# A full-height fourth transposition, and 176 instead of 256 moving columns in two groups of attention matmuls

**Trace summary.** The page is one execution under the profiler, slowest core; times in us unless marked ns, Lnnn a source line. Parts: engine busy times, 40 slices in busy tenths (PEclk is TensorE's granted clock), DMA queues, the critical chain, the costliest instruction groups (busy, mean ns, idle before and its releaser), DMA issues.

```text
span 425.5 us, 8573 instructions
## 1 busy us (share of the span) xinstructions
PE 404.1 (95%) x2812; PEld 364.7 (86%) x2812; DVE 259.8 (61%) x808; ACT 200.8 (47%) x540; POOL 189.3 (44%) x282
## 2 busy tenths in 40 slices
PE   3299999999999999999999999999999899999996
PEld 3157989898989889898989898988989779999996
DVE  2784666666666566666566666565676758763532
ACT  1146555554455455545555445545556343432430
POOL 0538753355245535532553354255525444713240
PEclk9999999999999999999999999999999969999999
DMA  7700014100300030002003010300010000000001
GB/s 235 248 1 2 1 27 161 51 27 0 113 0 25 0 111 0 25 8 103 25 0 99 12 25 0 111 0 25 0 39 0 1 2 2 2 1 26 25 2 51
DMA packets 7344, 16.82 MB, mean 40 GB/s; under 512 B 916, under 2 KB 2204, under 8 KB 7196
## 3 DMA queue, kind: packets, MB, share of 16 engines
q1 hardware_dynamic: 6336, 13.64, 10.1%
q10 hardware_dynamic: 988, 2.92, 1.9%
HBM read 15.50 MB, written 1.06 MB: 39 GB/s over the span
## 4 chain that ended last, share of the span: by engine, by line
PE 89%; DVE 6%; DMA 2%; ACT 1%; issue 1%; SPq 0%; DVEq 0%; ACTq 0%
PE bank L191 29%; PE bank L193 25%; PE bank L192 25%; PE bank L488 3%; DMA x_sb<-in_x 2%; PE bank L485 2%; PE bank L487 2%; PE bank L486 2%; PE bank L410 1%; DVE root L786 1%; PE bank L428 1%; DVE acc L796 1%; DVE root L784 1%; DVE root L785 1%; DVE stats L764 0%
## 5 line engine op out<-in xcount | busy, mean ns | idle before, releaser
L675 ACT ACTIVATE prob<-prob,nmax 128x176 f32<-128x176 f32 (+1 forms) x128 | 59.9, 469 | 90.6 <-DVE nmax L848 90.6
L277 POOL TENSOR_TENSOR prob<-prob,rinv 128x176 f32<-128x176 f32 x64 | 30.7, 480 | 151.7 <-DVE rinv L856 151.7
L862 DVE TENSOR_TENSOR pT_lo<-bank,pT_hi 128x432 fp32r<-128x432 f32 x64 | 38.9, 608 | 40.7 <-ACT pT_hi L681 40.7
L191 PE MATMUL bank<-hT_hi,wqk_hi 128*128 128x512 f32 x128 | 52.5, 410 | 0.0
L681 ACT ACTIVATE pT_hi<-bank 128x432 fp32r<-128x432 f32 x64 | 33.8, 529 | 35.4 <-PE bank L488 35.4
L193 PE MATMUL bank<-hT_hi,wqk_lo 128*128 128x512 f32 x128 | 50.3, 393 | 0.0
L836 DVE TENSOR_TENSOR qkT_lo<-bank,qkT_hi 128x512 fp32r<-128x512 f32 x64 | 43.7, 685 | 10.7 <-ACT qkT_hi L668 10.7
L192 PE MATMUL bank<-hT_lo,wqk_hi 128*128 128x512 f32 x128 | 50.1, 392 | 0.0
L668 ACT ACTIVATE qkT_hi<-bank 128x512 fp32r<-128x512 f32 x64 | 38.1, 595 | 14.3 <-PE bank L193 14.3
L848 DVE CUSTOM_DVE_ANT_0 prob<-bank,mask_sb 128x176 f32<-128x176 f32 (+1 forms) x128 | 43.7, 379 | 0.1
L856 DVE RECIPROCAL rinv<-rsum 128x2 f32<-128x2 f32 x64 | 10.6, 166 | 46.8 <-ACT prob L675 46.6
(11 more groups left out here) (115 smaller groups left out, 1216.9 us busy)
## 6 DMA issues: line engine op xcount, KB each, us to landing
wqk_raw<-in_wattn SPq DMA_DIRECT2D x8, 512.0 KB, 5.2
wffn_raw<-in_wffn SPq DMA_DIRECT2D x8, 384.0 KB, 3.3
wv_raw<-in_wattn SPq DMA_DIRECT2D x8, 256.0 KB, 5.3
wo_raw<-in_wattn SPq DMA_DIRECT2D x8, 256.0 KB, 2.7
wmod_sb<-in_wmod ACTq DMA_DIRECT2D x1, 1024.0 KB, 12.7
gates_bc<-gates_scratch ACTq DMA_DIRECT2D x1, 1024.0 KB, 4.6
out<-acc SPq DMA_DIRECT2D x8, 128.0 KB, 2.0
wmod_sb<-in_wmod ACTq DMA_DIRECT2D x1, 512.0 KB, 6.1
```

The lines of the kernel that those rows point to most:

```text
L191: pe.matmul(psum, a_hi, b_hi, start=first, stop=False)
L277: pool.tensor_tensor(prob[:, r, 0, 0:REACH], prob[:, r, 0, 0:REACH], rinv[:, r, 0:1].broadcast_to([P, REACH]), ALU.mult)
L675: act.activation(p, p, ACT.Exp, bias=nmax[:, i % 2, t:t + 1], scale=-1.0, accum_out=rsum[:, i % 2, t:t + 1]).then_inc(exp_done, 1)
L862: dve.tensor_tensor(lo, pT_bank[:, 0:S + REACH], f(hi), ALU.subtract).then_inc(pT_lo, 1)
```

**Timings so far.**

- median of 3 runs: 427.32 us
- lowest and highest run: 426.25 and 427.65 us
- span of the profiled execution: 425.5 us
- granted TensorE clock, mean over the span: 0.992 of full
- TensorE matmuls, busy: 404.1 us, 95%
- TensorE weight loads, busy: 364.7 us, 86%
- VectorE, busy: 259.8 us, 61%
- ScalarE, busy: 200.8 us, 47%
- GpSimd, busy: 189.3 us, 44%

**Computes.**

```python
mod = (_silu(c) @ wmod).reshape(4, 6, 1, -1)      # sa, ca, ga, sb, cb, gb
h = _layernorm(x) * (1 + ca) + sa
q, k, v = heads(h @ Wq), heads(h @ Wk), heads(h @ Wv)
local = jnp.abs(q_pos - kv_pos) < 32
glob = (q_pos < 16) | (kv_pos < 16)
scores = jnp.einsum('bhqd,bhkd->bhqk', q, k) * SCALING + where(local | glob, 0, -inf)
out = jnp.einsum('bhqk,bhkd->bhqd', softmax(scores), v)
x = x + ga * (merge(out) @ Wo)
h = _layernorm(x) * (1 + cb) + sb
x = x + gb * ((_silu(h @ w_gate.T) * (h @ w_up.T)) @ w_down.T)
```

**Patch.** The scores of the first query tile are computed for 176 keys instead of 256, and the weighted sum's second step, which has the values of the first key tile as its weights, moves 176 queries instead of 256. The fourth transposition takes all 128 partitions and all 128 columns of the identity instead of 48 of each, and writes 128 columns of PSUM instead of 48; the copy that reads them still reads 48.

```diff
-                cols = slice(b * S, (b + 1) * S)
-                for t in range(2):
-                    last = halves(pe, score_bank[i % 2][:, t * S:(t + 1) * S],
+                for t, keys in ((0, REACH), (1, S)):
+                    last = halves(pe, score_bank[i % 2][:, t * S:t * S + keys],
                                   [q[:, half, head, 0, b * S + t * P:b * S + (t + 1) * P] for q in qkT],
-                                  [q[:, half, head, 1, cols] for q in qkT], True, True)
+                                  [q[:, half, head, 1, b * S:b * S + keys] for q in qkT], True, True)
                 last.then_inc(scores_ready, 1)
...
                 pe.transpose(pT_bank[:, S:S + P], pr[:, 0, 0:P], ident[:, :])
-                pe.transpose(pT_bank[:, S + P:S + REACH], pr[0:FAR, 1, 0:P], ident[0:FAR, 0:FAR])\
-                  .then_inc(pT_ready, 1)
+                pe.transpose(pT_bank[:, S + P:2 * S], pr[:, 1, 0:P], ident[:, :]).then_inc(pT_ready, 1)
...
-                for slot, t in ((0, 1), (1, 0)):
-                    last = halves(pe, oT_bank[:, 0:S],
+                for slot, t, queries in ((0, 1, S), (1, 0, REACH)):
+                    last = halves(pe, oT_bank[:, 0:queries],
                                   [w[:, t0 + t, head * DH:(head + 1) * DH] for w in v],
-                                  [p[:, slot, :] for p in pT], slot == 0, slot == 1)
+                                  [p[:, slot, 0:queries] for p in pT], slot == 0, slot == 1)
                 last.then_inc(oT_ready, 1)
```

**Estimate beforehand.** The prediction took TensorE to bound the stretch and subtracted 17.9 us for the transposition and 4.8 us for the narrower matmuls from 427.3 us, giving about 405 us. The range was 397 to 474 us.

**Outcome.** The edit saved 4.6% of the run time.

The changed kernel takes 408.1 us (median of 4 runs, 406.5 to 408.5), against 427.14 us (426.25 to 427.65) for the kernel before: a ratio of 0.9544, with a 95% interval of 0.9521 to 0.9566, or 19.0 us less. The profiled execution took 408.08 us and spans 406.3 us; the span before was 425.5 us.

The account below looks back on a forecast made before the run.

Parts of the forecast that it names:

- TensorE bounds the stretch: Where the change acts, 89% of the chain is TensorE's own work, so instruction spacing goes almost one for one into time.
- The short transposition: Fourth transposition, 48 rows: three spacings around it total 0.62 us; full height saves 0.28 us per unit, 17.9 us in all.
- The 384 narrower matmuls: Six 176-column matmuls in each of 64 rounds: 0.0125 us saved each, floor 0.105 us, 4.8 us in all.
- The way to the other side: 176-column fp32r matmuls lose single-pass pace: 282 ns each, 62 us more in all, about 472 us; chance of slower 0.26.

**Why the prediction was right, and where a term was off.**

The main cause is the fourth transposition's height. Alone, at full height, it took the kernel from 427.16 to 410.41 us, 16.8 of the 19.0 us that the whole change brought (408.1 us). The forecast was 405 us, faster, within a range of 397 to 474 us.

- **TensorE bounds the stretch, so its spacings go into the time one for one.** Right. TensorE's waits hardly moved (those for the probabilities' low part stayed at 2.5 us in all), its matmuls are still busy for 95% of the span, and the gains of the two parts, timed alone, add up to that of both: 16.8 + 2.4 against 19.0 us.
- **The short transposition costs 0.28 us in each of 64 units, because weight loads cannot hide next to work of another height: 17.9 us.** Right in cause, a little high in size. From the third transposition to the second matmul behind the four, the starts went from 0.62 to 0.34 us apart; 16.8 us came of it. The reason was only read into the gaps, and two runs bore it out. On the kernel with the full-height transposition, one 256-column matmul per unit cut to 48 partitions cost 23.8 us (434.19 us), with its weight load 0.21 us behind the start of the matmul ahead, where loads otherwise start together with it. Three such matmuls side by side cost no more than one (433.27 us). So the price is paid at the two borders, about 0.2 us each, and neither by few columns nor by the 48 rows themselves. The Trainium skill states in "TensorEngine Tiling (Array Packing)", Key Properties, that changing the tiling mode, not just the tile, drains TensorE; the 0.20 to 0.23 us spacings at either border against 0.12 us inside fit that if 48 rows among 128 are such a change of mode, which no run here shows.
- **The 384 narrower matmuls gain 0.0125 us each, 4.8 us, since weight loads set a floor of 0.105 us.** A floor is there, but the term was twice too large, and this is the step that was off. Alone, the 176 columns brought 2.4 us (424.79 us). Three narrow matmuls and the spacing behind them take 0.46 us instead of 0.47; over all units 0.022 us is gained in a group of three, instead of 0.0375. So a matmul went from about 0.119 us (0.593 us over five spacings) to 0.112, not to 0.105; the gain is the difference of two nearly equal numbers, and a floor set 0.007 us too low about doubles it. (The forecast's own figures, 0.12 and 0.105 us, would even give 0.015 us each, 5.8 us.) Cutting the same matmuls to 64 columns, which leaves out part of the scores and of the weighted sum, left the time at 408.06 us, so from 176 columns down to 64 the width no longer counts. That the floor is the weight load fits the loads' starts, 0.10 to 0.12 us apart, but no run changed the width of a load. The Trainium skill, in "TensorE: Matmul & The Clock Gate", section "LDWEIGHTS (loading the stationary operand)", puts a weight load at its columns divided by 1.2, in ns, which is an estimate of 107 ns for the 128 columns here; the spacings of 0.11 us agree with it, while the records of single loads, 0.14 and 0.19 us long, overlap and are longer.
- **The way to the other side, narrow fp32r matmuls at the pace of plain f32, 472 us.** Did not happen: a matmul of 176 columns takes 0.112 us, where the forecast put 0.282 us on this case. That price was misread as well. It came from the mean of eight records of 512 columns, 819 ns, which mixes two paces and takes lengths of records for spacings. The timeline of the kernel before has these matmuls four by four:

```profile
20.00 3.57 PE L410 MATMUL bank<-wmod_sb,silu_c 128*4 128x512 f32 x4
34.98 1.88 PE L410 MATMUL bank<-wmod_sb,silu_c 128*4 128x512 f32 x4
```

The instruction behind them starts at 23.50 and at 36.79 us, so the first four took 0.88 us each, early in the kernel, and the other four, which stand among matmuls of the attention, 0.45; the granted clock reads full in both stretches, and why the first four are slower stays open. By the faster pace, an estimate from these rows, 176 columns would take 0.155 us, 0.035 us more than 0.12, about 13 us in all, and the case would have ended near 423 us, below the kernel before. The chance of 0.26 for slower and the upper end of 474 us rested on that mean.

Not tried: other heights between 48 and 128 partitions, so from which height on the border appears stays open, as does how the 0.2 us divides between emptying the array and the load behind it.

**What to carry to other kernels.**

In a stretch where TensorE is never idle, look at the distance between starts and at the rows of each matmul. Here one instruction with 48 of 128 partitions among full-height ones cost 0.28 us as a 48-column transposition and 0.38 us as a 256-column matmul. So pad such an instruction to full height, or put the short ones side by side so that they share two borders. Narrowing the moving side helped only down to a floor: with a new set of 128 weight columns for every matmul it was 0.11 us, and 256 fp32r columns at 0.12 us are already nearly there.

**What was not expected of the hardware.**

A change of height with 256 columns costs more (0.38 us, 23.8 us in all) than the 48-column transposition did (0.28 us, 16.8 us). Most of the difference lies behind the short instruction: the next one starts 0.31 us after the 256-column matmul, and started 0.19 us after the transposition. I read this as the columns themselves, which the next load cannot hide behind; no run at other widths tests it. And single records mislead: behind a shorter instruction a matmul starts 0.02 or 0.03 us later by the trace, and its successor about 0.20 us after that, so only the sum over a group can be compared.
